# One program block for three stages, with early gathers, page clears spread over the batches and two-part page steps

## The edit

All three stages go into one block, so that an engine passes from one to the next when its own waits allow. TensorE waits for the page tables, and at the third stage for the last reads of its banks; SyncE no longer waits for the stores. The buffers `rows`, `qkT` and `res3` of the third stage are set aside ahead of the second. `sorted_out` is one array for each of q, k and v, and a pair of pages that straddles two of them is stored by two DMAs; `leaf_place` holds places counted within one array. Eight gathers (q and k of the first batch) are issued by GpSimd between pairs of pages of the second stage, each group behind the stores of its array; q of the second batch comes next, then v of the first, then the order of before. The pages are cleared in slices over all three arrays, two slices in each of the first two batches and the others later; a scatter waits for the slices that its batch can reach. The step that works out the pages is in two functions, and the second part comes later among the units of a batch. The weight table `w2q` is loaded in the last batch in place of the second, and the other two tables ahead of the first page loads. Thirty warming matmuls stand behind the page tables, where 36 stood ahead of them.

```diff
--- before.py
+++ after.py
...
-CLEARS = 8
-ZERO_CHUNK = -(-ALL_SLOTS // CLEARS)
-SORTED = CLEARS * ZERO_CHUNK * P
+FIRST_PAGES, FIRST_CLEARS = 20, 4
+SORTED = ALL_SLOTS * P
 LR = 32
 BW = D + LEAF_W
 W1, W2 = LEAVES * KC * LEAF_W, LEAVES * D
 NR = 16
+DEEP, LOADS, YT, HID, OUTS = 4, 8, 3, 3, 6
+HALF = P // 2
+PAIRS2 = -(-ALL_SLOTS // 2)
+SCATTER_AT = (4, 7, 10, 13, 17, 21, 25, 29)
+GATHER_AT = (38, 40, 42, 44, 59, 62, 65, 68)
+WARM = 30
...
+def clear_pages(n):
+
+    if n < FIRST_CLEARS:
+        step = FIRST_PAGES // FIRST_CLEARS
+        return step * n, step * (n + 1)
+    first = FIRST_PAGES + T * (n - FIRST_CLEARS)
+    return first, min(first + T, SLOTS)
...
-ROUTES = {"batch": Route(14, 16, 18, 19, 20, 21, 23, 23, 27, {}),
-          "last": Route(6, 8, 9, 10, 11, 12, 14, 15, 17,
+ROUTES = {"batch": Route(14, 16, 18, 19, 20, 21, 23, 23, 30, 27, {}),
...
+def leaves_of(p):
+
+    return len({(2 * p + a) // SLOTS for a in members(p)})
+
+
+def stored(n, last):
+
+    return 16 * sum(leaves_of(p) for p in range(n, last, OUTS))
...
-        sorted_out = nc.dram_tensor("sorted_out", (ALL_SLOTS * P, D), F32, kind="Internal").ap()
+        sorted_out = [nc.dram_tensor(f"sorted_out_{r}", (SLOTS * P, D), F32, kind="Internal").ap() for r in "qkv"]
...
+        def gather_rows(pool, b, r, t):
+
+            n = T * b + t
+            pool.indirect_dma_start(rows[:, b % 2, r, t, :], None, sorted_out[r],
+                                    bass.IndirectOffsetOnAxis(ap=leaf_place[:, r, n:n + 1], axis=0)).then_inc(
+                                        gathered[r][b % 2], 16)
+
+        def rows_stored(pool, r):
+
+            last = -(-SLOTS * (r + 1) // 2)
+            for n in range(OUTS):
+                pool.wait_ge(out_stored[n], stored(n, last))
...
+                    first, last = clear_pages(n)
+                    for r in range(BR):
+                        rows = sorted_in[P * (SLOTS * r + first):P * (SLOTS * r + last), :]
+                        load(rows.rearrange("(s p) d -> p s d", p=P),
+                             zeros[:, :].unsqueeze(1).broadcast_to([P, last - first, D]), cleared)
...
+                    if b < 2:
+                        clear(2 * b)
                     sp.wait_ge(pv_done, UNITS * b + 1)
                     load(ctx_in[:, :, :], rows_of(ctx, b + 1), ctx_loaded)
-                    clear(4 * b + 1)
                     max_rows(at, 1)
-                    clear(4 * b + 2)
+                    clear(2 * b + 1 if b < 2 else FIRST_CLEARS + b - 1)
                     max_rows(at, 2)
+                    if b == 1:
+                        clear(FIRST_CLEARS)
+                    if b == B - 2:
+                        clear(FIRST_CLEARS + B - 2)
...
-                        load(flat(w2q[:, :, :]), w2_tables[0], w2q_loaded)
...
+                load(flat(w2q[:, :, :]), w2_tables[0], w2q_loaded)
...
+                        pool.wait_ge(cleared, 16 * BR * (FIRST_CLEARS + b - 1))
...
+                def pages_end(b):
...
+                    dve.tensor_tensor(leaf_place[:, :, T * (b - 1):T * b], place_f[:, :, :],
+                                      part_c[:, PARTS:PARTS + BR].unsqueeze(2).broadcast_to([P, BR, T]),
+                                      ALU.subtract).then_inc(leaf_placed, 1)
...
-                keep_warm(36)
...
+                    if leaves_of(p) == 1:
+                        r, s = divmod(2 * p, SLOTS)
+                        sp.dma_start(sorted_out[r][P * s:P * (s + n), :].rearrange("(a p) d -> p a d", p=P),
+                                     o_out[:, p % OUTS, 0:n, :]).then_inc(out_stored[p % OUTS], 16)
+                    else:
+                        for a in members(p):
+                            r, s = divmod(2 * p + a, SLOTS)
+                            sp.dma_start(sorted_out[r][P * s:P * (s + 1), :],
+                                         o_out[:, p % OUTS, a, :]).then_inc(out_stored[p % OUTS], 16)
+
+                load_table(sp, flat(w2[1][:, :, :]), w2_tables[1], w2k_loaded)
+                load_table(sp, flat(w2[2][:, :, :]), w2_tables[2], w2v_loaded)
...
-                load_table(sp, flat(w2[1][:, :, :]), w2_tables[1], w2k_loaded)
-                load_table(sp, flat(w2[2][:, :, :]), w2_tables[2], w2v_loaded)
...
-                for n in range(OUTS):
-                    sp.wait_ge(out_stored[n], 16 * len(range(n, PAIRS2, OUTS)))
...
+                    if p in GATHER_AT:
+                        r, t = divmod(GATHER_AT.index(p), T)
+                        if t == 0:
+                            pool.wait_ge(leaf_placed, B)
+                            rows_stored(pool, r)
+                        gather_rows(pool, 0, r, t)
...
+                pe.wait_ge(links, len(ROUTE_LINKS) * B)
+                pe.wait_ge(bias_split, 7)
...
+                pe.wait_ge(leaf_set, 1)
+                keep_warm(pe, WARM)
                 pe.wait_ge(b1_set, 2)
...
+                    gather_rows(pool, 1, 0, t)
+                rows_stored(pool, BR - 1)
+                for t in range(T):
+                    gather_rows(pool, 0, BR - 1, t)
+                for b in range(1, B):
+                    for r in range(1 if b == 1 else 0, BR):
...
+                pe.wait_ge(t_done, PAIRS2)
+                pe.wait_ge(h_done, PAIRS2)
+                pe.wait_ge(o_done, PAIRS2)
...
+        late = keep.enter_context(ExitStack())
+        rows, qkT, res3 = final_tiles(late)
...
+        with nc.Block() as block:
+
+            @block.sync
+            def _(sp):
+                sync_1(sp)
+                sync_2(sp)
+                sync_3(sp)
...
```

More of the change, by code:

```diff
@@ L80, with __init__ @@
 class Route:
-    def __init__(self, stats, norm, yT, node, one, rank, start, page, pos, scatters):
+    def __init__(self, stats, norm, yT, node, one, rank, start, page, end, pos, scatters):
         self.stats, self.norm, self.rank, self.page, self.scatters = stats, norm, rank, page, scatters
+        self.end = end
         self.a = {yT: [("yT", k) for k in range(KC)], one: [("one",)]}
         self.d = {node: [("node",)], start: [("start",)], pos: [("pos",)]}
-ROUTES = {"batch": Route(14, 16, 18, 19, 20, 21, 23, 23, 27, {}),
-          "last": Route(6, 8, 9, 10, 11, 12, 14, 15, 17,
+ROUTES = {"batch": Route(14, 16, 18, 19, 20, 21, 23, 23, 30, 27, {}),
+          "last": Route(6, 8, 9, 10, 11, 12, 14, 15, 22, 17,
                         {18: (0, 1, 2), 19: (3, 4), 24: (5, 6), 25: (7, 8), 26: (9, 10), 27: (11,)}),
-          "tail": Route(0, 1, 2, 3, 4, 5, 6, 7, 8, {})}
+          "tail": Route(0, 1, 2, 3, 4, 5, 6, 7, 7, 8, {})}
 LATE_AT = 0
@@ L210, with members @@
                "page"]
+def members(p):
+    return range(min(2, ALL_SLOTS - 2 * p))
+def leaves_of(p):
+    return len({(2 * p + a) // SLOTS for a in members(p)})
+def stored(n, last):
+    return 16 * sum(leaves_of(p) for p in range(n, last, OUTS))
 def program(nc, x, ctx, wq, wkv, wout, bout, c_ident, c_mask, c_leaf, c_path, c_part, c_node, c_gate, c_bias, w1_tables,
@@ L231, in program @@
         ve, rstd = sb("ve", [P, T]), sb("rstd", [P, T])
-        place = sb("place", [P, BR, TILES], U32)
+        place, leaf_place = sb("place", [P, BR, TILES], U32), sb("leaf_place", [P, BR, TILES], U32)
         w2q = sb("w2q", [P, LEAVES, D])
@@ L263, in program @@
         x1_stored = sem("x1_stored")
+        out_stored = [sem(f"out_stored{n}") for n in range(OUTS)]
+        gathered = [[sem(f"gathered{r}{k}") for k in range(2)] for r in "qkv"]
+        t_done, h_done, o_done, leaf_set = sem("t_done"), sem("h_done"), sem("o_done"), sem("leaf_set")
         chain = sem("chain")
@@ L314, in scatter_rows, with final_tiles @@
                                     y1[:, t, :], None).then_inc(scattered[r], 16)
+        def final_tiles(es):
+            return (es.enter_context(nc.sbuf_tensor("rows", [P, 2, BR, T, D], F32)),
+                    es.enter_context(nc.sbuf_tensor("qkT", [P, 2, 2, 2, KC, N], F32R)),
+                    es.enter_context(nc.sbuf_tensor("res3", [P, 2, T, D], F32)))
+        def gather_rows(pool, b, r, t):
[7 more added lines that the diff above has]
+                pool.wait_ge(out_stored[n], stored(n, last))
         def load_square(queue, dst, src, signal):
@@ L338, in normalise, with attention_stage @@
             last.then_inc(signal, 1)
-        with ExitStack() as es:
+        def attention_stage(es):
             def sb1(name, shape, dt=F32):
@@ L353, in program @@
             node = sb1("node", [P, KC, NR * BR])
-            part_c = sb1("part_c", [P, PARTS])
+            part_c = sb1("part_c", [P, PARTS + BR])
             gates, zero_b = sb1("gates", [NR * BR, N], BF16), sb1("zero_b", [LR * BR, N], BF16)
@@ L367, in program @@
             place_f = sb1("place_f", [P, BR, T])
+            ks, identb = sb1("ks", [P, H, J], BF16), sb1("identb", [P, P], BF16)
             parts = work[:, 0:4608].bitcast(BF16).rearrange("p (c s n) -> p c s n", c=PARTS, s=3)
@@ L407, in a_slot, with sync @@
```

(111 more changed lines are left out.)

30 lines of the change are left out of this document (7 added, 23 removed).

## The program it belongs to

```python
def _fff(x, node_w, node_b, w1, b1, w2, b2):
    xf = x.reshape(-1, D)
    cur = jnp.zeros((N,), jnp.int32)
    for _ in range(DEPTH):                       # 4
        score = jnp.einsum('nd,nd->n', xf, node_w[cur]) + node_b[cur]
        cur = 2 * cur + 1 + (score >= 0).astype(jnp.int32)
    sel = jax.nn.one_hot(cur - N_NODES, N_LEAVES, dtype=xf.dtype)
    hidden = jax.nn.relu(jnp.einsum('nd,ldh->lnh', xf, w1) + b1[:, None, :]) * sel.T[:, :, None]
    return (jnp.einsum('lnh,lho->no', hidden, w2) + sel @ b2).reshape(Bx, Sx, D)

def _L0_ffn_ref(x, ...):
    q, k, v = (_fff(x, ...) for each of q, k, v)
    attn = softmax(jnp.einsum('bqd,bkd->bqk', q, k) / 16, axis=-1)
    return jnp.einsum('bqk,bkd->bqd', attn, v)

x = x + _L0_xattn_ref(_layernorm(x), ctx_1024, Wq, Wkv, Wout, bout)
x = x + _L0_ffn_ref(_layernorm(x), ...)
```

## Where the time went without the edit

| | |
|---|---|
| time, median of 3 | 1362.95 us (1353.64 to 1367.82) |
| the profiled execution | 1362.39 us, its span 1360.4 us |
| PE busy | 1213.7 us (89%) |
| DVE, ACT, POOL busy | 869.5, 707.2, 530.2 us |
| 1020 to 1056 us | PE busy 27.49 of 36, granted clock 0.94 |
| 1056 to 1070 us | PE busy 13.40 of 14, granted clock 0.79, DMA share 0.99 |
| 1070 to 1206 us | PE busy 127.94 of 136, POOL 86.11, granted clock 0.99, DMA share 0.86 |
| 1206 to 1226 us | PE busy 5.46 of 20, granted clock 0.57 |
| 1226 to 1360 us | PE busy 122.65 of 134, granted clock 0.96 |

### Its profile

The page is one execution under the profiler, slowest core; times in us unless marked ns, Lnnn a source line. Parts: engine busy times, 40 slices in busy tenths (PEclk is TensorE's granted clock), DMA queues, the critical chain, the costliest instruction groups (busy, mean ns, idle before and its releaser), DMA issues. The chain is left out here.

```text
span 1360.4 us, 22972 instructions
## 1 busy us (share of the span) xinstructions
PE 1213.7 (89%) x8307; PEld 637.8 (47%) x8307; DVE 869.5 (64%) x1371; ACT 707.2 (52%) x1490; POOL 530.2 (39%) x864
## 2 busy tenths in 40 slices
PE   6699998998899999989999998989987899958998
PEld 5234354334435433543443354344323566637887
DVE  4776676776687777768777776777713233325776
ACT  3065655664565656556555655656650354424553
POOL 2413001433135142413424242342441676657771
PEclk9589899998999999999999999999879899978999
DMA  3881755636055233505423450542030998843552
GB/s 112 104 256 27 149 123 184 131 51 199 1 73 102 76 48 59 144 1 71 98 82 44 62 144 2 71 91 74 13 128 31 362 287 262 260 151 105 178 179 86
DMA packets 125327, 157.16 MB, mean 116 GB/s; under 512 B 13248, under 2 KB 105888, under 8 KB 124704
## 3 DMA queue, kind: packets, MB, share of 16 engines
q1 hardware_dynamic: 115184, 129.47, 39.2%
q0 software_dynamic: 9216, 25.18, 6.5%
q10 hardware_dynamic: 816, 1.05, 0.2%
HBM read 59.31 MB, written 58.33 MB: 86 GB/s over the span
## 5 line engine op out<-in xcount | busy, mean ns | idle before, releaser
L661 ACT ACTIVATE shared<-ps_a 128x512 f32<-128x512 f32 (+1 forms) x1020 | 457.9, 521 | 243.3 <-PE ps_a L1064 238.0
L782 DVE TENSOR_REDUCE rowmax<-ps_d 128x1 f32<-128x640 f32 (+3 forms) x512 | 506.3, 1019 | 108.5 <-PE ps_d L1045 102.5
L1064 PE MATMUL ps_a<-qs,ks 98*128 98x512 bf16 (+1 forms) x1020 | 282.8, 351 | 11.5 <-DMA qs<-mrow 5.7
L1042 PE MATMUL ps_d<-ks,qs 96*128 96x512 bf16 x512 | 205.6, 402 | 57.2 <-DVE rowmax L782 41.2
L1082 PE MATMUL ps_o<-shared,v_sb 128*17 128x512 f32 (+3 forms) x2048 | 235.4, 529 | 8.3 <-ACT pv_sb L717 4.7
L1064 PEld LDWEIGHTS ps_a<-qs,ks 98*128 98x128 bf16 x1020 | 78.6, 99 | 218.9 <-ACT shared L661 131.4
L1044 PE MATMUL ps_d<-ks,qs 96*128 96x128 bf16 (+3 forms) x512 | 159.5, 312 | 0.0
L594 POOL TENSOR_TENSOR carrier_p<-half 128x1 f32<-128x1 f32 x128 | 25.1, 196 | 334.4 <-ACT shared L661 334.4
L1045 PE MATMUL ps_d<-maskb,identb 128*128 128x128 bf16 x512 | 116.3, 227 | 0.0
L603 POOL TENSOR_TENSOR work<-rest,work 128x1024 bf16<-128x1024 f32 x24 | 51.1, 2130 | 162.9 <-DVE work L818 162.9
L1420 DVE COPY o_out<-ps 128x512 f32<-128x512 f32 (+1 forms) x71 | 48.8, 688 | 101.1 <-PE ps L1472 94.7
(11 more groups left out here) (172 smaller groups left out, 1674.0 us busy)
## 6 DMA issues: line engine op xcount, KB each, us to landing
ks<-work SPq DMA_DIRECT2D x192, 128.0 KB, 4.6
sorted_in<-zeros SPq DMA_DIRECT2D x8, 2304.0 KB, 11.1
y_in<-sorted_in SPq DMA_DIRECT2D x70, 256.0 KB, 4.0
sorted_out<-o_out SPq DMA_DIRECT2D x70, 256.0 KB, 4.3
qs<-work SPq DMA_DIRECT2D x192, 64.0 KB, 4.3
work<-in_x_dram SPq DMA_DIRECT2D x8, 512.0 KB, 6.2
ctx_in<-in_ctx_dram SPq DMA_DIRECT2D x8, 512.0 KB, 6.2
res<-in_x_dram SPq DMA_DIRECT2D x8, 512.0 KB, 5.3
```

Of the source, the lines that this page charges most:

```text
L661: act.activation(probs[:, u % 3, h, c:N], a_slot(own, ("e", u, h))[:, c:N], ACT.Exp, scale=SCALE1).then_inc(a_done, 1)
L782: dve.tensor_reduce(rowmax[:, h // HG, t, h % HG:h % HG + 1], s[:, 0:N + P * (t + 1)], AX.X, ALU.max, negate=True).then_inc(d_done, 1)
L1042: pe.matmul(s[:, 0:N], q, ks[0:SK, h, 0:N], start=True, stop=True)
L1064: pe.matmul(s[:, c:N], ks[0:SK + 2, HG * g + h, tiles(jt)], qs[0:SK + 2, HG * g + h, c:N], start=True, stop=True).then_inc(a_full, 1)
```

## Expected

The prediction took three stages in a row, each bounded by TensorE or what feeds it. Its terms, 16 + 5 + 4 - 2 + 5 + 2 = 30 us saved, gave about 1333 us, range 1318 to 1347.

## Timing with the edit

The edit saved 3.1% of the run time.

The changed kernel takes 1321.28 us (median of 4, 1317.82 to 1325.49), beside 1365.38 us for the kernel before (median of 4, 1353.64 to 1372.77); the ratio is 0.969, with a 95% interval of 0.9657 to 0.9723. The profiled executions have spans of 1316.0 and 1360.4 us, 44.4 us apart.

A forecast was written before the change was run, and what follows sets the result against it.

The forecast's parts named there:

- the second seam: Between the leaf pages and the second attention: early gathers shorten TensorE's wait for rows, about 15 us plus 1 us barrier, 16 us.
- the first seam: Between the first attention and the leaf pages: without the barrier the first page load goes sooner after the last scatter, 5 us.
- the first stage: The first attention, to about 1047 us: 5 us saved by moving the w2q load and about 2 us by spreading clears.
- w2q out of the second batch: First attention, third batch: it no longer begins behind the w2q load, which now comes in the last batch, 5 us saved.
- The spread clears: First attention: clears spread over seven batches instead of two, about 2 us saved.
- The tables out of the page loads: Leaf layers: two weight tables no longer sit among page loads, where they stopped TensorE for 3.05 us, 4 us saved.
- the gathers' cost to the pages: Leaf layers: eight gathers cost GpSimd 10 us in a stage where it is only slightly faster than TensorE, 2 us lost.
- The forecast's way to the other side: Five later batches pay 6.5 us each for clears, 32 us, and gathers delay pages 10 us: 1380 us; slower by over 1% 0.03.

## Afterwards

### Why the prediction was right in direction and short by a third

The change saved 44.1 us (1365.38 to 1321.28 us), where 30 were forecast. It has two main causes: the head start of the gathers at the second seam, without which the changed kernel took 1332.52 us (11.2 us more), and the page step in two parts, which alone in the kernel before saved 11.4 us (1363.16 to 1351.74) and which the forecast did not price. The w2q load and the first seam follow with 6.9 and 5.3 us; the four come to about 35 us (an estimate, since the parts do not quite add up).

- **The step that failed: the first stage was given 7 us, 5 for w2q and 2 for the clears, and the page step was left out of the sum.** The first stage gave 24.1 us by the traces. In each of six batches VectorE ran a chain of small operations (1.94 us from the first to the last, most of them 0.14 to 0.2 us on one column) ahead of row maxima that TensorE's next score tile needed, and TensorE stood for 1.98 us (2.18 in one batch). Moved seven units later, with nothing else changed, the chain stops TensorE no more: the undisturbed batches lose 1.8 to 2.0 us each, and the six lose 11.4 us in all. The share of VectorE (64% of the span) hid it; the row of the wait, `1.98 <-DVE rowmax`, was in the trace of before and stood in each of these batches. The Trainium skill, VectorE: DVE Perf Modes, in its section on the TRN2 errata, says that operations with their source in SBUF pay a fixed extra cost per instruction, not one in proportion to their size. The trace agrees in part: one column took 0.14 to 0.16 us, and 48 columns 0.20 and 0.23 us, but 0.67 us in a third operation.
- **A wait can cost more than its length.** With the page step in one part again in the changed kernel, the same 1.98 us wait was followed by the lower clock in five of the six batches (a granted clock of 0.74 to 0.77 over some 7 us; two matmuls of 512 columns in 0.99 us instead of 0.60), which cost about 1.5 us more for each such batch; undoing that part there cost 16 us, not 11. The Trainium skill, TensorE: Matmul & The Clock Gate, Part 1, names two levels of the clock, 1.2 and 2.4 GHz; 0.99 against 0.60 us agrees with a fall to the lower one.
- **w2q out of the second batch, forecast 5 us: right, a little more.** With the load put back the kernel took 1328.2 us, 6.9 more, and the third batch 124.89 us instead of 117.64, with a wait of 5.17 us where the kernel before has 5.00.
- **The spread clears, forecast 2 us: not shown.** Putting the eight clears back gave 1325.13 us with a range that overlaps that of 1321.28; the first batch was 3.4 us longer, and the seventh 3.9 us shorter because its second clear no longer stood ahead of the stacked key tiles that TensorE needs (a wait of 2.40 us).
- **The first seam, forecast 5 us: 5.3 us**, from the last store of the first stage to the first page turned. The mechanism was right: the first page load came 2.4 us behind the issue of the last scatter, where 2.5 was forecast. The seam stayed at 27.7 us with the page step, w2q, the clears and the gathers undone, so the gain belongs to the single block and what came with it; the moved warming matmuls and the earlier tables were not tried alone.
- **The tables out of the page loads, forecast 4 us, and the gathers' cost to the pages, forecast 2 us.** The sum, 2 us, is what the traces show (149.89 to 147.88). The first term was too small: the wait of 3.05 us among the page loads went to 0.44, and TensorE was busy for 3.4 us less over the pages (141.36 to 137.91), its granted clock 1.00 instead of 0.97, which is 6 us together. Against that, its small waits there grew from 3.7 to 7.5 us. Whether the gathers make them stays open: without gathers in the second stage the pages took 143.87 us in one kernel and 148.08 in another, with them 147.9 to 152.2 us in four.
- **The second seam, forecast 16 us: 12.9 us.** The forecast took the gathers to come earlier and TensorE to keep its pace from there. The first was right in place and size: the second batch's k rows were turned 15.0 us behind the last eviction (VectorE's last copy of the pages) instead of 31.0. But the trace of the kernel before shows no wait of TensorE ahead of that turn; it had waited 10.0, 3.1 and 3.6 us for q and k of the first batch and q of the second, 16.8 us in all. After the change its waits for gathers are 3.2 us for those k rows and 2.7 us in four waits for q. The second was not so: the first four output stores are 16.1 us apart, where 15.4 to 15.6 was the rule before. The twelve gathers of a batch take 15.0 us of GpSimd (1.25 us each), nearly the whole of such a 15.4 us, so TensorE stays close behind them. The barrier, counted as 1 us, was worth nothing: with one block and late gathers the first output came 51.0 us behind the last eviction, as with the barrier (51.1).
- **The forecast's way to the other side**, each later batch paying 6.5 us for its clear, did not happen: the batches with one clear took 117.64 us.

So the time fell into the forecast range with the page step missing from the sum; the other terms that could be measured were within 4 us of it. Of the 24.1 us of the first stage, 5.7 lie ahead of the first store and 3.0 in the last batch. The first stretch took 187.7 to 188.7 us in the four traces with the spread clears and 191.1 to 194.6 in the four with the eight, so the clears gave some of it there and cost 3.9 us in the seventh batch. The kernel with late gathers has the same program up to the end of the last batch and took 101.2 us in it, as the kernel before did (101.0), so the 3.0 us belong to that one execution and not to the change.

### What to carry to other kernels

List the waits of the bounding engine in one steady period before pricing a change: an off-path engine at 64% busy still stopped it once per batch, and moving a 1.9 us chain of tiny operations out of the way saved as much as hiding eight gathers. Price a head start by the count of transfers ahead of the one that is waited for, and take off what the issuing engine may cost the stage that it now shares. Where a long transfer is put in a queue matters by what stands behind it: a table ahead of the next batch's inputs cost 7 us, the same table in the last batch nothing that these runs show.

### What was not expected of the hardware

With the page step in one part and the rest of the change in place, the same wait of 1.98 us, at the same place of the same program, left the clock at its full level in the sixth batch (119.50 us) and was followed by the lower level in the fourth (120.94 us). Stretches of that kernel around the wait, the fourth batch and then the sixth; the granted clock is the third number from the end:

```profile
515.34:525.41 10.07, 7.22 (x45) 3.24 (x45) 8.54 (x23) 5.03 (x10) 4.51 (x3) 0.87 0.68 108
...
756.35:766.30 9.95, 7.11 (x51) 3.00 (x49) 9.05 (x25) 5.71 (x11) 5.17 (x5) 1.00 0.39 90
```

In the kernel before, the clock behind this wait fell in the second batch alone (0.73) and stayed full in the other five. What decides between the two was not tried.
